# A change of order in the first attention of a small transformer: the pass for the maxima ahead of the scores in odd steps

**Trace summary.** The page is one execution under the profiler, slowest core; times in us unless marked ns, Lnnn a source line. Parts: engine busy times, 40 slices in busy tenths (PEclk is TensorE's granted clock), DMA queues, the critical chain, the costliest instruction groups (busy, mean ns, idle before and its releaser), DMA issues.

```text
span 1260.0 us, 14710 instructions
## 1 busy us (share of the span) xinstructions
PE 1072.4 (85%) x5516; PEld 615.9 (49%) x5516; DVE 817.4 (65%) x1190; ACT 642.3 (51%) x781; POOL 484.8 (38%) x244
## 2 busy tenths in 40 slices
PE   2557999989999999989999966988888878866998
PEld 2446545545554545545554664532222323325888
DVE  4754687787687787787775253978888887525000
ACT  2344545544554455445544223277788776825233
POOL 3130767667667766666776226220000000004300
PEclk9889999999999999999999987989999999978999
DMA  5934111111211211111110007501111111000000
GB/s 137 124 88 146 34 42 42 51 50 29 64 26 51 58 36 48 53 33 52 51 29 23 15 23 245 181 34 42 40 62 51 40 39 39 10 24 0 26 13 14
DMA packets 45314, 68.11 MB, mean 54 GB/s; under 512 B 11238, under 2 KB 32041, under 8 KB 45017
## 3 DMA queue, kind: packets, MB, share of 16 engines
q1 hardware_dynamic: 32700, 60.89, 18.2%
q10 hardware_dynamic: 12544, 6.29, 1.7%
HBM read 26.15 MB, written 20.45 MB: 37 GB/s over the span
## 4 chain that ended last, share of the span: by engine, by line
PE 65%; DVE 22%; ACT 5%; issue 4%; SPq 2%; POOL 1%; DMA 1%; ACTq 0%; DVEq 0%; POOLq 0%
PE PS L1285 13%; PE PS L1236 7%; PE PS L1440 7%; DVE MC L1046 6%; DVE MC L955 6%; PE PS L1394 6%; PE PS L1270 5%; PE PS L1204 4%; PE PS L1271 4%; PE PS L1548 4%; PE PS L1511 3%; DVE RQ L968 3%; PE PS L1339 2%; DVE WL L936 2%; PE PS L1171 1%
## 5 line engine op out<-in xcount | busy, mean ns | idle before, releaser
L575 POOL TENSOR_TENSOR PA<-PA 128x1024 f32<-128x1024 f32 x140 | 332.4, 2374 | 100.8 <-ACT PA L728 91.4
L955 DVE TENSOR_REDUCE MC<-PS 128x1 f32<-128x1024 f32 x192 | 233.5, 1216 | 134.0 <-PE PS L1236 133.4
L728 ACT ACTIVATE PA<-PS 128x1024 f32<-128x1024 f32 x192 | 196.7, 1026 | 179.4 <-PE PS L1271 179.3
L1046 DVE TENSOR_REDUCE MC<-PS 128x1 f32<-128x512 f32 x384 | 239.2, 683 | 52.1 <-PE PS L1394 52.1
L791 ACT ACTIVATE PA<-PS 128x1024 f32<-128x1024 f32 x192 | 194.0, 1024 | 63.0 <-PE PS L1426 60.9
L1285 PE MATMUL PS<-PA,V 128*64 128x512 f32 x768 | 186.2, 605 | 0.4 <-ACT DRO L710 0.3
L1394 PE MATMUL PS<-QK 64*128 64x512 f32 x384 | 142.7, 464 | 39.3 <-DVE MC L1046 27.6
L1270 PE MATMUL PS<-QK 128*128 128x512 f32 x384 | 160.9, 419 | 0.2 <-ACT QK L703 0.2
L1236 PE MATMUL PS<-QK 128*128 128x512 f32 x384 | 127.8, 414 | 37.2 <-DVE MC L955 37.2
L1271 PE MATMUL PS<-QK 128*128 128x512 f32 x384 | 152.1, 396 | 0.0
L1426 PE MATMUL PS<-QK 64*128 64x512 f32 x384 | 134.6, 464 | 18.6 <-ACT QK L771 15.8
(11 more groups left out here) (161 smaller groups left out, 1358.9 us busy)
## 6 DMA issues: line engine op xcount, KB each, us to landing
QK<-QK SPq DMA_DIRECT2D x48, 256.0 KB, 2.9
VD<-BIG ACTq DMA_DIRECT2D x16, 384.0 KB, 3.2
V<-VD SPq DMA_DIRECT2D x12, 512.0 KB, 3.9
DRO<-RQ SPq DMA_DIRECT2D x192, 32.0 KB, 1.8
QK<-QI SPq DMA_DIRECT2D x12, 512.0 KB, 3.7
QK<-KI SPq DMA_DIRECT2D x12, 512.0 KB, 4.6
KI<-PA SPq DMA_DIRECT2D x12, 384.0 KB, 5.1
QI<-QK SPq DMA_DIRECT2D x6, 384.0 KB, 4.0
```

Of the source, the lines that this page charges most:

```text
L575: nc.gpsimd.tensor_tensor(psum_of(u), prob(g), psum_of(u), ALU.add).then_inc(psum_step, 1)
L728: nc.scalar.activation(prob(g).rearrange("p (x n) -> p x n", x=2), slot(k), ACT.Exp, scale=D1 ** -0.5)\
L955: nc.vector.tensor_reduce(MC[:, u % 2, i:i + 1], B1, AX.XY, ALU.max, negate=True).then_inc(rowmax, 1)
L1046: nc.vector.tensor_reduce(MC2[:, n % 2, i, e, hh:hh + 1], PS[:, (2 * w + e) % 3, :], AX.X, ALU.max)\
```

**Timings so far.**

| | value |
|---|---|
| median of 3 runs | 1266.02 us |
| the profiled execution, its own time | 1262.04 us |
| its span | 1260.0 us |
| TensorE matmul busy over the span | 1072.4 us (85%) |
| VectorE busy | 817.4 us (65%) |
| ScalarE busy | 642.3 us (51%) |
| GpSimd busy | 484.8 us (38%) |
| from 300 to 400 us (inside the first attention): matmul, VectorE, ScalarE, GpSimd busy | 94.12, 75.50, 50.59, 66.75 us of 100 |
| granted TensorE clock from 150 to 700 us | 1.00 |
| `b_job` matmuls (L1236) from 300 to 640 us: idle before, ended by the reduction L955 | 19.4 us |

**Task.**

```python
h = token_features(x)                         # three convolutions of one-hot ids, layer norm; 192 channels
# first attention: 12 heads of 64, batch 2, 1024 positions
qkv = einsum("bnd,od->bno", layernorm(h), qkv_w) + qkv_b
scores = einsum("bhnd,bhmd->bhnm", q, k) / sqrt(64)
attn = softmax(scores, axis=-1)               # the maximum of each row of queries is taken off first
o = einsum("bhnm,bhmd->bhnd", attn, v)
h = h + einsum("bnk,ok->bno", o, proj_w) + proj_b
h = h + ffn(layernorm(h))                     # a second attention (12 heads of 16), its projection, an MLP
```

**Patch.** In odd steps TensorE's queue has `b_job` at the head of the step, ahead of `m_job` and `c_job`; in even steps it stays behind `c_job` and `a_job`. The second half of queries and keys of unit u+2 moves from step 2 to step 4, the sums of the exponentials of unit u-1 with their reciprocal from step 4 to step 2. The two halves of `low_w` move from step 3 to steps 5 and 6, and the copy of the weights' high part on ScalarE from step 2 to step 4. The work itself is the same.

```diff
--- before.py
+++ after.py
@@ -314,8 +314,8 @@
         NU = len(UNITS)
         WG = 4
         LEAD = 2
-        A_AT = {0: 0, 2: 1}
-        D_AT = 4
+        A_AT = {0: 0, 4: 1}
+        D_AT = 2
         LAST = 4
 
         RING1 = [("M", 0)]
@@ -731,7 +731,7 @@
                         high(u + 2, A_AT[i])
                     if i == 0 and u > 0:
                         copy_o(u - 1)
-                    if i == 2 and (u + 3) % WG == 0 and u + 3 < NU:
+                    if i == 4 and (u + 3) % WG == 0 and u + 3 < NU:
                         high_w((u + 3) // WG)
             copy_o(NU - 1)
             layer_norms(1)
@@ -930,11 +930,10 @@
                                                         in1=bias[:, 1, 0:ch], op0=ALU.mult, op1=ALU.add))
                 dve.wait_ge(dve_step, cnt[0])
 
-            def low_w(nth):
-                for r in range(2):
-                    dve.wait_ge(wh_done, nth + 1)
-                    nc.vector.tensor_tensor(WL[:, r, :, :], WRAW[:, r, :, :], WH[:, r, :, :].bitcast(F32), ALU.subtract)\
-                        .then_inc(wl_done, 1)
+            def low_w(nth, r):
+                dve.wait_ge(wh_done, nth + 1)
+                nc.vector.tensor_tensor(WL[:, r, :, :], WRAW[:, r, :, :], WH[:, r, :, :].bitcast(F32), ALU.subtract)\
+                    .then_inc(wl_done, 1)
 
             def low(u, h):
 
@@ -977,7 +976,8 @@
                     nc.vector.tensor_tensor(OT[rows_, b, p, half, :], ORAW[rows_, :], REC[rows_, :], ALU.mult)\
                         .then_inc(ot_done, 1)
 
-            low_w(0)
+            for r in range(2):
+                low_w(0, r)
             for u in range(2):
                 for h in range(2):
                     low(u, h)
@@ -999,8 +999,8 @@
                         outputs(u - 2)
                     if i in A_AT and u + 2 < NU:
                         low(u + 2, A_AT[i])
-                    if i == 3 and (u + 3) % WG == 0 and u + 3 < NU:
-                        low_w((u + 3) // WG)
+                    if i in (5, 6) and (u + 3) % WG == 0 and u + 3 < NU:
+                        low_w((u + 3) // WG, i - 5)
                     if i == D_AT and u > 0:
                         recip(u - 1)
             outputs(NU - 2)
@@ -1305,13 +1305,15 @@
             pe.wait_ge(v_copied, 2 * TB)
             for u in range(NU):
                 for i in range(KB):
+                    w = KB * (u + 1) + i + LEAD
+                    if i % 2 == 1 and w < KB * NU:
+                        b_job(w)
                     if i == KB - 1 and u + 1 < NU:
                         m_job(u + 1)
                     c_job(u, i)
                     if i in A_AT and u + 2 < NU:
                         a_job(u + 2, A_AT[i])
-                    w = KB * (u + 1) + i + LEAD
-                    if w < KB * NU:
+                    if i % 2 == 0 and w < KB * NU:
                         b_job(w)
                     if i % 2 == 0 and KB * u + i > 0:
                         v, j = (u, i - 2) if i else (u - 1, KB - 2)
```

**After the run.** Change in run time: -0.73%.

| | before | after |
|---|---|---|
| median | 1264.99 us (7 runs, 1261.28 to 1266.17) | 1255.67 us (7 runs, 1253.64 to 1258.13) |
| ratio of the times | 1 | 0.9927, 95% interval 0.9917 to 0.9938 |
| profiled execution, span | 1262.04, 1260.0 us | 1255.54, 1253.4 us |
| VectorE busy | 817.4 us | 767.9 us |
| GpSimd busy | 484.8 us | 486.0 us |

The kernel became 9.3 us faster by the medians. The two profiled spans lie 6.6 us apart, since the profiled execution of before (1262.04 us) was one of its quickest. Between the transposes of the first and of the last unit's maxima the traces show 568.5 and 561.1 us, 7.4 us less, so the gain lies in the first attention.

What follows compares the result with a forecast made beforehand. TensorE's in-order queue was taken to set the pace in the first attention. Removed waits of 0.97 us against added 2.0 to 2.1 us, taken as 0.8 us net loss over 22 units, gave 18 us: 1284 us, range 1274 to 1292.

Steps and rivals of the forecast that it cites:

- the weights' split costs about what it did, since it delays a reduction in either place: First attention, VectorE: moving the split of the weights was to change its cost hardly at all; no separate saving was counted.
- 0.5 us of wait in step 7: First attention, TensorE: the pass, now at 439.49, waits for the reduction before it, which ends at 439.96; 0.5 us added.
- Both waits of the pass for the maxima that should vanish: First attention, steps 4 and 6: idle 0.41 and 0.56 us removed by issuing passes earlier, 0.97 us saved in a unit.
- The wait in step 2: First attention, TensorE: with the half of queries and keys moved to step 4, the pass waits about 1.2 us.
- The wait for the copied maxima: Between transposes and next unit's scores: the pass no longer fills 0.46 us while ScalarE copies; estimated 0.3 to 0.45 us wait.
- The forecast's sign for the plain units: First attention: added waits outweigh removed ones, net loss at most 1.1 us, taken as 0.8 us a unit over 22 units.
- Its own way to a faster kernel (1245 us): Step 1's reduction early enough, or freed steps 4 and 6 carry over: 22 x 0.97 = 21 us saved; chance of faster 0.09.

**Why the prediction was wrong.**

**The main cause of the outcome.** The kernel became faster (1264.99 to 1255.67 us, forecast 1284) because VectorE's split of the weights (`low_w`, two halves), 4.55 us long under GpSimd's sums of the exponentials, was moved to where it takes 0.42 and 1.25 us. It happens in five of 24 units; the others are called plain here. Measured from one unit's transposes of the maxima to the next unit's, four of these went from 26.6 to 24.6 us; the fifth lies in the first two intervals, which together went from 51.3 to 48.7. With that split alone moved in the kernel before, from step 3 to step 6, the time fell from 1265.18 to 1251.84 us; with the whole change but both halves in one step, one of them under a sum, it was 1266.31, and the gain was gone. With most of GpSimd's work left out of the kernel before, its order and VectorE's program untouched, the split took 0.76 us in its old place and the kernel 1250.93 us.

**The step that failed: "the weights' split costs about what it did, since it delays a reduction in either place".** This term of the forecast was nothing, and it was worth five times some 2 us. It took the split's duration as a property of the operation. In truth each half needs some 0.4 us (0.76 for both with GpSimd's sums cut to 32 of 1024 columns), and the rest of its 2.3 us was standing still until a sum ended. Both engines' rows show it side by side: halves from 455.03 to 459.58, sums from 454.42 to 459.30. The forecast rested on rows of VectorE and TensorE alone, none of GpSimd. In the new place the halves delay no pass at all: the second ends at 461.02, before the next reduction has its input. The Trainium skill, SBUF — State Buffer, section "SBUF: two separate sides", states the rule: VectorE and GpSimd share one pair of SBUF ports as an exclusive lock, which a VectorE operation with two SBUF inputs and a GpSimd operation that reads SBUF hold for their whole length against each other. The traces agree for the splits, held up by sums; they have no case in which VectorE held up a sum for long. They agree, too, for operations outside the rule: with six of seven sums cut short, reductions from PSUM kept their mean (1216 and 1218 ns), and so did the low parts of queries and keys, with one input in PSUM (751 ns each time).

**The same mistake, a second time: 0.5 us of wait in step 7.** The forecast let TensorE's pass for the maxima in step 7 wait for the reduction of step 6, which it took at its old place, behind a split of the maxima that lasts 1.74 us. In the new order GpSimd is idle for some 1.05 us just when that split comes (433.19). It takes 0.20 us, the reduction of step 6 ends at 435.26, the pass of step 7 starts at 435.79, and nothing waits. With 1.74 us there the pass would have waited for an estimated 0.6 us, by the distances of the old order; no run tried this alone.

**What was right.** Both waits of the pass for the maxima that should vanish did (0.41 and 0.56 us, in steps 4 and 6). The wait in step 2, forecast as 1.2 us, is there (1.05 us of idle), because the outputs and the low parts stand between two reductions and the half of queries and keys no longer covers them. The wait for the copied maxima, forecast as 0.3 to 0.45, is there with 0.21. So a plain unit has 1.05 + 0.21 - 0.97 = 0.29 us more idle, and it grew from 24.26 to 24.57 us. The forecast's sign for the plain units was right and its size (0.8) too large by the wait in step 7. Its own way to a faster kernel (1245 us), in which only the removed waits count, is not what happened: the wait in step 2 is there in 20 units.

**The sum.** From the first to the last transposes of the maxima: 16 plain intervals at +0.32 are +5.1 us, four with weights at -2.04 are -8.2, the first two together -2.6, the last one, in which no halves of queries and keys are made, -1.8 (it has 0.65 us of waits instead of 1.80, and none in step 2): together -7.5, where the traces have -7.4. The forecast had only the first of these terms, at +0.8 in 22 units, which made 18 us. Of the 25 us between +18 and -7.4, the wait in step 7 that did not come is 22 x 0.5 = 11, and the weights are an estimated 5 x 2.36 = 12 (such a unit took 26.62 us before, against 24.26 for a plain one, and takes no more than a plain one after). The second decides the sign: with the wait in step 7 put right alone, the forecast would still have said slower.

The new order without the weights' relief is a loss. With the sums cut short in both, the kernel after took 1258.56 and the kernel before 1250.93 us; of these 7.6 us, 4.0 lie in the first attention by the traces. And the kernel before with the weights' split alone moved took 1251.84 us, 3.8 us less than the whole change (1255.67).

What each of the remaining parts of the change does alone, the passes first in odd steps, the halves and the sums exchanged, was not tried; the 0.3 us of a plain unit is put down to single waits by the traces only. The whole change with the weights' split left in step 3 was not tried either: the low part of the weights would be overwritten there before step 4 has used it.

**What to carry to other kernels.**

When GpSimd works from SBUF beside VectorE, take no duration of a VectorE operation with two SBUF inputs from one trace as its cost: hold its start and end against GpSimd's timeline, and ask where the new order will put it. A duration that comes in two sizes for one shape (1.74 and 0.20 us here) is the mark. Whether it costs anything is another question: the maxima's split stood still in nearly every unit of the old order, and the plain units took the same 24.3 us once it no longer did. A rare operation in such a place can outweigh the common path: 5 units at -2 us beat 16 at +0.3.

**What the runs showed of the hardware that was not expected.**

- The time that VectorE stands still behind a GpSimd sum is shown as busy time of the VectorE instruction and not as a wait, and no releaser of these operations names GpSimd. VectorE's busy time fell from 817.4 to 767.9 us with the same instructions, while the idle time before the three groups was 1.8 us in all before and 1.6 after.
- A VectorE operation that waits gets in between two sums that run back to back. Before, with two sums in 4.88 us, one half of the weights' split ended with each of them (4.55 us for both); the first was not held for both sums. In the kernel with both halves in step 5 the two took 2.92 us, to the end of the first sum and not of the second.
- An operation on 8 elements a partition is held to the end of the sum, as one on 256 is. The first part of the maxima's split took 1.74 us under a sum that had begun 0.67 us before it, its second part 2.26 us (463.73 to 465.99) in a unit with weights, under a sum from 463.57 to 465.93; with nothing beside them each takes 0.20 us.
